# Graph network kernel: squares spread instead of values in the filter stage, spread by TensorE and seeded by ScalarE in the last one

### Which function is being tuned?

```python
# layer 1: filters made from the edge value e = adj[b,i,j]
g  = exp(coeff * (e - offsets)**2)                   # 64 radial functions
Wf = (ssp(g @ W1.T + b1) @ W2.T + b2) * A * A        # A = adj, so the square of the edge value
y  = einsum('bjf,bijf->bif', h @ Wa.T, Wf)           # then two small dense layers
# layer 3
pre = (h @ (W[:d] - W[d:]))[:, :, None] + (h @ W[d:])[:, None] + b
x   = x + max(relu(pre) * adj[..., None], axis=2)
```

### Which lines change?

Rows of squares are stored in DRAM beside the bf16 parts of the values. In the filter stage the one-hots are made by comparing squares with squares; they stay bf16 and gather three bf16 parts of the senders' features (`RPARTS`, made by ScalarE and POOL), VectorE multiplies the gathered rows, straight from PSUM, by the spread squares, and POOL does the sums over the slots. `AREP` has four buffers there, `GS` has one. In the last stage the values are no longer spread by DMA: the bf16 parts are loaded on 3 partitions, TensorE spreads them into banks 4 and 5, and ScalarE copies them out to `AREP`. The receivers' terms are added up once for each group (`PT`), and ScalarE writes them into the PSUM banks ahead of the gather, in place of six matmuls. VectorE keeps a running maximum over three steps and folds the slots after it.

The cores of the diff (waits and buffers of small work left out):

```diff
@@ SyncE, filter stage and last stage
-    sp.dma_start(ZB[k % 2][0:3, :], vb_rows[:, T, row_of(q), :])
+    for g in range(2):                       # load_parts: two row groups of 3 partitions
+        sp.dma_start(ZB[w][g * NG:g * NG + 3, :], vb_rows[:, T, row_of(q), g * GC:(g + 1) * GC])
...
 loads3(m, k):
+    sp.wait_ge(s_l3["spread"], due(n))
+    load_parts(T, q, u)
     sp.wait_ge(s_l3["z"], due(n - 1))
     sp.dma_start(OHB[u], ones_at[n])
-    sp.wait_ge(s_l3["mul"], due(n - 1))
-    sp.dma_start(AREP[u], va_rows[T, row_of(q), :].to_broadcast([128, EC]))
@@ GpSimd, filter stage
-    nc.gpsimd.tensor_tensor(plain(OHV[u]), plain(OHB[u]), by_slot(AA[v]...), ALU.mult).then_inc(s_l1["ohv"], 1)
+    pool.wait_ge(s_l1["prod"], j + 1)
+    nc.gpsimd.tensor_tensor(two, two, slots(M[w], q, 2, 4), ALU.add).then_inc(s_l1["half"], 1)
+    ...                                      # and the folds down to one slot, as VectorE had them
@@ VectorE, filter stage
+    dve.wait_ge(s_l1["wf"], j + 1)           # step k - 2
+    dve.wait_ge(s_l1["gs"], j + 1)
+    dve.wait_ge(s_l1["fold"], due(j - 1))
+    nc.vector.scalar_tensor_tensor(M[w], bank(3, 2), b2c, GS, ALU.add, ALU.mult).then_inc(s_l1["prod"], 1)
+    dve.wait_ge(s_l1["gath"], j + 1)         # step k - 1
+    dve.wait_ge(s_l1["prod"], due(j))
+    nc.vector.tensor_tensor(GS, bank(5, 2), AREP[(k - 1) % 4], ALU.mult).then_inc(s_l1["gs"], 1)
+    nc.vector.tensor_tensor(plain(OHB[u]), by_slot(AA[v]...), plain(rep), ALU.is_equal)   # step k + 1
@@ VectorE, last stage
-    dve.wait_ge(s_ar[w], SPREAD + (j - w) * 8 + 16)
+    dve.wait_ge(s_l3["rep"], j + 1)
-    nc.vector.scalar_tensor_tensor(M[w], bank(2 * w, 2), 0.0, AREP[w], ALU.max, ALU.mult)
+    nc.vector.scalar_tensor_tensor(out, bank(2 * w, 2), 0.0, AREP[w], ALU.max, ALU.mult)
+    if q < 6 and q % 3:
+        nc.vector.tensor_tensor(M[0], M[0], M[1], ALU.max).then_inc(s_l3["run"], 1)
+    if q % 3 == 2:
+        ...                                  # half and fold, once for three steps
@@ ScalarE, filter stage
-    nc.scalar.copy(GS[w], bank(5, 2)).then_inc(s_l1["gc"], 1)
@@ ScalarE, last stage
+    T, q, n = edge_step(m, k + 1)
+    if on(n) and q < 6:
+        act.wait_ge(s_l3["mul"], due(n - 1))
+        act.wait_ge(s_l3["ptc"], T + 1)
+        nc.scalar.copy(plain(bank(2 * ((k + 1) % 2), 2)), by_slot(PT[...], 2, 4)).then_inc(s_l3["seed"], 1)
+    T, q, n = edge_step(m, k)
+    if on(n):
+        act.wait_ge(s_l3["spread"], n + 2)
+        act.wait_ge(s_l3["mul"], due(n - 1))
+        nc.scalar.copy(AREP[k % 2], bank(4, 2)).then_inc(s_l3["rep"], 1)
@@ TensorE, filter stage
-    last = mm(bank(5 + g), g4(RS[v], (q // 3) * 2 + g), OHV[w][:, g * GC:(g + 1) * GC], start=True, stop=True)
+    for w3 in range(3):
+        for g in range(2):
+            last = mm(bank(5 + g), g4(RPARTS[v][:, w3], (q // 3) * 2 + g), OHB[w][:, g * GC:(g + 1) * GC],
+                      start=(w3 == 0), stop=True, skip_group_check=True)
@@ TensorE, last stage
+    T, q, n = edge_step(m, k + 1)
+    if on(n):
+        pe.wait_ge(s_z[u], SPREAD * 2 + (n - u) * 16 + 32)
+        pe.wait_ge(s_l3["rep"], due(n))
+        for g in range(2):
+            last = mm(bank(4 + g), onesb[g * NG:g * NG + 3, :], ZB[u][g * NG:g * NG + 3, :], start=True, stop=True)
+        last.then_inc(s_l3["spread"], 1)
     T, q, n = edge_step(m, k)
-    pe.wait_ge(s_l3["mul"], due(n - 1))
+    pe.wait_ge(s_o3[u], (n - u) * 8 + 16)
     if q < 6:
-        for g in range(2):
-            for w in range(3):
-                mm(bank(2 * u + g), g4(PARTS[v][:, w, 0, :], (q // 3) * 2 + g), by_slot(identb[:, :], 1, 4), ...)
-        pe.wait_ge(s_o3[u], (n - u) * 8 + 16)
+        pe.wait_ge(s_l3["seed"], T * 6 + (q + 1))
         for g in range(2):
             for w in range(3):
                 last = mm(bank(2 * u + g), g4(PARTS[v][:, w, 1, :], (q // 3) * 2 + g), OHB[u][...], start=False, ...)
```

More of the change, by code:

```diff
@@ L67, in active, with ahead @@
     return not isinstance(h, int) or 0 <= h < n
+def ahead(value):
+    return min(value, G) if isinstance(value, int) else value
 def group_steps(eng, body, depth, head=6):
@@ L79, in group_steps, with edge_steps, edge_step @@
         body(t, t % 2)
-def edge_steps(eng, body, lead, depth):
-    for k in range(-lead, 2 * STEPS):
+def edge_steps(eng, body, lead, depth, per=2):
+    for k in range(-lead, per * STEPS):
         body(0, k)
-    with eng.Fori(1, G // 2 - 1) as m:
-        for k in range(2 * STEPS):
+    with eng.Fori(1, G // per - 1) as m:
+        for k in range(per * STEPS):
             body(m, k)
[L90 to L96, removed]
+    for k in range(per * STEPS + depth):
+        body(G // per - 1, k)
+def edge_step(m, k, per=2):
+    return m * per + k // STEPS, k % STEPS, m * per * STEPS + k
 def with_lists(body, depth, lists, first, last, extra=0):
@@ L216, in build @@
         s_l1 = {n: sem(f"l1_{n}") for n in (
-            "cmp", "aa", "aav", "ohv", "z", "sq", "g", "pre", "ex", "ln", "wf", "gath", "gc", "prod", "half", "quarter", "fold", "vt", "vtc",
+            "cmp", "aa", "z", "sq", "g", "pre", "ex", "ln", "wf", "gath", "gs", "prod", "half", "quarter", "fold", "vt", "vtc",
             "un", "y")}
-        s_ar = [sem("values_spread0"), sem("values_spread1")]
+        s_ar = [sem(f"squares_spread{k}") for k in range(4)]
         s_z = [sem("radii_spread0"), sem("radii_spread1")]
@@ L235, in build @@
         s_vm = [sem(f"maps_stored{k}") for k in range(4)]
-        s_l3 = {n: sem(f"l3_{n}") for n in ("c1", "r1", "c2", "c3", "ptl", "z", "mul", "half", "quarter", "fold", "vt", "vtc", "un", "max", "tr", "x")}
+        s_l3 = {n: sem(f"l3_{n}") for n in ("c1", "r1", "c2", "c3", "ptl", "pt", "ptc", "seed", "spread", "rep", "z", "mul", "run", "half", "fold", "vt", "vtc", "un", "max", "tr", "x")}
         s_o3 = [sem("l3_one_hots0"), sem("l3_one_hots1")]
-        s_gl = {"adj": s_o3[0], "cap": s_l3["c1"], "pick": s_l3["mul"], "q": s_l3["z"], "pre": s_l3["un"],
+        s_gl = {"adj": s_o3[0], "cap": s_l3["half"], "pick": s_l3["mul"], "q": s_l3["z"], "pre": s_l3["un"],
                 "acc": s_l3["fold"], "x": s_l3["x"]}
         s_out = sem("out_stored")
-        s_flag = sem("flag_made")
         c = Carve()
@@ L268, in build @@
         TOPR = [c(GB * KEEP) for _ in range(2)]
+        ROWQ = [c(N), c(N)]
+        LROWQ = [c(N) for _ in range(4)]
         REST = [c(N) for _ in range(GB)]
@@ L283, in build @@
         c = Carve()
-        AREP = [c(EC) for _ in range(2)]
-        RS = [c(GC), c(GC)]
+        AREP = [c(EC) for _ in range(4)]
         BD = [c(GC), c(GC)]
@@ L300, in build @@
         ATV = [c(N), c(N)]
+        RPARTS = [c(3 * GC // 2, BF16).rearrange("p (k n) -> p k n", k=3) for _ in range(2)]
+        RREM = c(GC)
         c = Carve()
@@ L444, in batch, with load_parts @@
                       .then_inc(s_bt[v], 16)
-            batch(0, 0, 2)
-            def loads(m, k):
-                T, q, n = edge_step(m, k + 2)
+            batch(0, 0, 18)
+            def load_parts(T, q, w):
+                for g in range(2):
+                    sp.dma_start(ZB[w][g * NG:g * NG + 3, :], vb_rows[:, bass.ds(T, 1), row_of(q), g * GC:(g + 1) * GC]
+                                 .rearrange("w a e -> w (a e)")).then_inc(s_z[w], 16)
+            def loads(m, k):
+                T, q, n = edge_step(m, k, 4)
+                u, v = k % 2, (k // STEPS) % 2
+                if on(n):
+                    sp.wait_ge(s_l1["cmp"], n + 1)
+                    sp.dma_start(ones_at[bass.ds(n, 1), :, :].rearrange("a p e -> (a p) e"), OHB[u]).then_inc(s_oh[u], 16)
+                if q == 6 and active(T, G) and active(T + 1, G):
+                    sp.wait_ge(s_l1["un"], due(T))
+                    batch(T + 1, 1 - v, 18)
+                T, q, n = edge_step(m, k + 3, 4)
+                if on(n):
+                    sp.wait_ge(s_l1["gs"], due(n - 3))
+                    sp.sem_inc(s_passed, 1)
+                    sp.dma_start(AREP[(k + 3) % 4], va_rows[bass.ds(T, 1), row_of(q), :].to_broadcast([128, EC]))\
+                      .then_inc(s_ar[(k + 3) % 4], 16)
+                T, q, n = edge_step(m, k + 4, 4)
                 if on(n):
@@ L451, in loads @@
                     sp.sem_inc(s_passed, 1)
[L452 to L465, removed]
+                    load_parts(T, q, u)
+            edge_steps(sp, loads, 4, 0, 4)
             for u in range(2):
@@ L616, in lists @@
                     pool.wait_ge(s_ls["parts"], due(c))
-                    split(ROWV[u][rows, :], PART[u][rows, :, :], RESTP[rows, 0, :], c + max(0, e), s_ls["parts"])
+                    split(ROWV[u][rows, :], ROWQ[u][rows, :], PART[u][rows, :, :], RESTP[rows, 0, :], c + max(0, e), s_ls["parts"])
                 if active(e, G):
@@ L655, in _ @@
-            edge_steps(pool, edges1, 3, 0)
+                T, q, j = edge_step(m, k - 2)
+                w = k % 2
+                if on(j):
+                    pool.wait_ge(s_l1["prod"], j + 1)
```

(140 more changed lines are left out.)

223 lines of the change are left out of this document (91 added, 132 removed).

### What did one profiled run look like?

The page is one execution under the profiler, slowest core; times in us unless marked ns, Lnnn a source line. Parts: engine busy times, 40 slices in busy tenths (PEclk is TensorE's granted clock), DMA queues, the critical chain, the costliest instruction groups (busy, mean ns, idle before and its releaser), DMA issues. The chain is left out here.

```text
span 1528.0 us, 21168 instructions
## 1 busy us (share of the span) xinstructions
PE 1267.8 (83%) x4996; PEld 631.8 (41%) x5028; DVE 1161.1 (76%) x2395; ACT 788.5 (52%) x1196; POOL 585.0 (38%) x537
## 2 busy tenths in 40 slices
PE   3465553999999999999999659999658888888887
PEld 2354442333333333333333336544443444434443
DVE  4698883788888888888877567333537999999997
ACT  2344463788888888888888347533660101101010
POOL 0556554444454454544444232266331212112120
PEclk9667586999999999999999989999789999999999
DMA  9110212444454454545544000000016787777876
GB/s 242 34 34 23 65 52 70 159 164 169 158 171 159 167 165 161 170 157 170 171 163 154 1 1 0 0 1 0 0 36 226 241 267 246 259 249 238 263 250 199
DMA packets 119043, 208.41 MB, mean 136 GB/s; under 512 B 19444, under 2 KB 57208, under 8 KB 118984
## 3 DMA queue, kind: packets, MB, share of 16 engines
q1 hardware_dynamic: 116008, 203.15, 40.5%
q10 hardware_dynamic: 2976, 4.59, 1.1%
HBM read 165.32 MB, written 38.17 MB: 133 GB/s over the span
## 5 line engine op out<-in xcount | busy, mean ns | idle before, releaser
L649 POOL TENSOR_TENSOR WORK<-WORK 128x1024 f32<-128x1024 bf16 x96 | 206.0, 2145 | 262.9 <-DVE WORK L897 262.9
L1473 PE MATMUL PS<-WORK,WT 128*128 128x512 f32 x448 | 219.0, 611 | 0.0
L914 DVE SCALAR_TENSOR_TENSOR WORK<-PS,COLB,WORK 128x1024 f32<-128x1024 f32 x112 | 143.7, 1283 | 57.2 <-PE PS L1473 56.5
L1483 PE MATMUL PS<-WORK 128*128 128x512 f32 x384 | 182.1, 597 | 3.5 <-POOL WORK L649 3.5
L1076 DVE SCALAR_TENSOR_TENSOR WORK<-PS,WORK 128x1024 f32<-128x1024 f32 x112 | 136.7, 1221 | 35.3 <-PE PS L1653 13.5
L1648 PE MATMUL PS<-identb,WORK 128*128 128x512 bf16 x576 | 141.4, 382 | 23.6 <-DVE WORK L1076 13.7
L1653 PE MATMUL PS<-WORK 128*128 128x512 bf16 x544 | 138.0, 382 | 17.5 <-DMA WORK<-one_hots 15.2
L1153 ACT ACTIVATE WORK<-X,STAT 128x128 f32<-128x128 f32 (+1 forms) x256 | 105.4, 485 | 90.6 <-DVE STAT L779 89.9
L1212 ACT COPY WORK<-PS 128x1024 f32<-128x1024 f32 x112 | 113.3, 1012 | 74.3 <-PE PS L1483 65.6
L897 DVE TENSOR_TENSOR WORK<-AT,WORK 128x1024 bf16<-128x1024 f32 x96 | 119.5, 1245 | 31.0 <-DMA WORK<-neighbour_rows 30.3
L714 POOL TENSOR_TENSOR WORK<-YR,WORK 128x1024 f32<-128x1024 bf16 (+1 forms) x16 | 39.8, 2490 | 250.4 <-ACT WORK L1332 250.3
(11 more groups left out here) (211 smaller groups left out, 2201.5 us busy)
## 6 DMA issues: line engine op xcount, KB each, us to landing
WORK<-neighbour_rows SPq DMA_DIRECT2D x224, 512.0 KB, 4.0
one_hots<-WORK SPq DMA_DIRECT2D x112, 256.0 KB, 2.1
WORK<-one_hots SPq DMA_DIRECT2D x112, 256.0 KB, 3.8
WORK<-adj_dram SPq DMA_DIRECT2D x32, 256.0 KB, 3.2
WORK<-YR SPq DMA_DIRECT2D x16, 256.0 KB, 3.8
out_dram<-X SPq DMA_DIRECT2D x16, 256.0 KB, 4.4
late_maps<-WORK SPq DMA_DIRECT2D x16, 192.0 KB
WORK<-late_maps SPq DMA_DIRECT2D x32, 64.0 KB, 3.1
```

Of the source, the lines that this page charges most:

```text
L649: nc.gpsimd.tensor_tensor(plain(OHV[u]), plain(OHB[u]), by_slot(AA[v][:, (q // 3) * 256:(q // 3 + 1) * 256], 2, 4), ALU.mult).then_inc(s_l ...
L914: nc.vector.scalar_tensor_tensor(M[w], bank(3, 2), b2c, GS[w], ALU.add, ALU.mult).then_inc(s_l1["prod"], 1)
L1473: last = mm(bank(3 + g), WT[:, W2, :], SP[w][:, g, :], start=True, stop=True)
L1483: last = mm(bank(5 + g), g4(RS[v], (q // 3) * 2 + g), OHV[w][:, g * GC:(g + 1) * GC], start=True, stop=True)
```

### How fast was the old version?

| | us |
|---|---|
| time, median of 3 runs | 1534.04 (1533.53 to 1540.7) |
| the profiled execution's own time | 1529.74 |
| its span | 1528.0 |
| TensorE (PE) busy | 1267.8 (83%) |
| VectorE (DVE) busy | 1161.1 (76%) |
| ScalarE (ACT) busy | 788.5 (52%) |
| GpSimd (POOL) busy | 585.0 (38%) |

### Faster or slower?

The edit cost 18.7% of the run time.

The changed kernel takes 1822.51 us (median of 4 runs, 1819.64 to 1825.07) against 1533.78 us for the kernel before in the same comparison: ratio 1.1874, 95% interval 1.1829 to 1.1919. The profiled execution has a span of 1822.7 us.

What follows compares the result with a forecast made beforehand. TensorE was to bound the first stage, a loop through VectorE, ScalarE and TensorE the last. 1534 - 53 (first stage) + 208 (loop) + 20 (clock) = 1709 us; predicted 1705 us, range 1610 to 1790, slower 0.89.

Steps and rivals of the forecast that it cites:

- the ring: Last stage: multiply, seed, copy, spread and gather wait on one another in turn; 5.5 us a step, 208 us more over 16 groups.
- Filter stage, 53 us saved: First stage, bound by TensorE: a step falls from 5.13 to about 4.65 us, 112 x 0.47 = 53 us saved.
- The radii matmuls: First stage, TensorE: these matmuls, now on different rows, cost perhaps 0.1 us less a step.
- The sums on POOL and the third VectorE operation: First stage: three VectorE operations of about 1.25 us and POOL's adds fit into about 4 us; TensorE keeps the order.
- Last stage, the new loop: Last stage: ScalarE's copy waits behind its seed, TensorE's spread precedes the gather, the next multiply needs the gather; 208 us more.
- The size of the loop, 5.5 us a step and 36.3 us for a group of seven: Last stage: multiply 1.22, seed 1.01, copy 1.01, spread 0.4, gather 1.52, handovers 0.3; seven steps 36.3 us against 23.3.
- the virtual one: Last stage: the step of each seven-step group with 24 short matmuls, put at about 6.8 us.
- The step ahead of it: Last stage: the step before the virtual one, with no seed ahead of it, put at about 2 us.
- The clock, 20 us: Last stage: TensorE, busy little over a third of each step, gets a lower granted clock, stretching matmuls by about 20 us.
- a kernel without the ring: Last stage: seed and copy do not wait behind the multiply, 3.33 us a step or less, kernel about 1475 us; faster 0.09.

### Why the prediction had the direction and the ring right, and came out too low

The main cause of the measured 289 us is the order of two ScalarE instructions in the last stage. The copy of the spread values of step k stands behind the seed for step k+1, and that seed waits for VectorE's multiply of step k-1; TensorE puts the next spread, which needs that copy, ahead of the gather. So multiply, seed, copy, spread and gather run one after the other in every step. With the two ScalarE instructions swapped, and nothing else, the kernel took 1501.5 us instead of 1822.5. TensorE's clock, which fell because the ring leaves TensorE waiting, is 104 us or more of it.

- **Filter stage, 53 us saved: nearly right.** It gave 46 us (569.2 to 522.8 us between the first and the last multiply). The gather came out as read: 100.5 us over 67 steps, 1.50 us instead of 1.88. The radii matmuls were to gain 0.1 us from their new rows and gained nothing, 398 ns a matmul before and after. The sums on POOL and the third VectorE operation stayed out of the way: TensorE is busy 394 of 400 us in this stage.
- **Last stage, the new loop: right.** The prediction said that the multiply, the seed, the copy, the spread and the gather would follow one another in every step. Cut at two different places, the ring gave way both times: the copy ahead of the seed on ScalarE brought the stage from 700 to 385 us, the spread behind the gather on TensorE to 440 us.
- **The size of the loop, 5.5 us a step and 36.3 us for a group of seven: right at the full clock, in part by errors that cancel.** With filler matmuls in TensorE's idle time, at a granted clock of 0.95, a group took 596.2 / 111 x 7 = 37.6 us on the mean, and 36.0 us where no matmul was slow. In that group the five ordinary steps took 5.2 to 5.3 us instead of 5.5 and the virtual one 6.5 instead of 6.8. The step ahead of it, which has no seed, took 3.25 us instead of 2: matmuls that are made once for each group stand in it (1.6 us), and the prediction had left them out.
- **The clock, 20 us: this step failed.** The prediction took matmul times at the full clock and added 20 us for the idle TensorE. Without the fillers the stage ran at a granted clock of 0.69 (1150 to 1750 us), a gather of six matmuls took 2.46 us instead of 1.52, and a group 44.2 us. With fillers the kernel took 106 us less (1716 us), so the term is at least 104 us, by the last stage alone, and not 20; the group of 36.0 us makes it about 130, an estimate. It was too small because the clock was taken for a small correction, while here nothing hides a slow matmul: gather, spread and the short matmuls of the virtual step all lie in the ring, and what they lose lengthens it in full. TensorE was busy for 54% of the stage and not for little over a third, as its matmuls took longer. The page before had the digits: in slices 1 to 6, where TensorE was about half idle too, the granted clock was 0.5 to 0.8. A rough estimate comes near it: a group has 6 x 1.52 us of gathers, 2.8 us of short matmuls in the virtual step (as one such step of the kernel before took them) and 7 x 0.4 us of spreads, 14.7 us in all; at the measured clock of 0.69 they would take 21.3 us, which is 6.6 us more a group and 106 us in 16 groups.
- **The sum and the range.** Between the two profiled executions, of 1528.0 and 1822.7 us, the filter stage gave 46 us, the last stage cost 330 us (226 that stayed with the fillers and 104 that the fillers took away), and the stretches before, between and behind the two cost 11 us (-6, +16 and +2), which the prediction put at nothing. The sum of 1709 us was short by 84 us for the clock, 18 us for what stayed in the last stage, 7 us for the filter stage and 5 us for the rest (the 11 us less the 6 by which its base of 1534 us lies above 1528.0). The clock's 84 us alone, added to the sum, give 1793 us, above the range's end of 1790.

The Trainium skill's page "TensorE: Matmul & The Clock Gate" (HAM oscillation — how this bites in real kernels) describes a loop whose bursts of matmuls are shorter than the waits between them, so that each burst starts at the low clock. This trace agrees in part. Behind 3.40 us of waiting one spread took 0.60 us and the gather behind it 2.74, where a gather took 1.5 us in the filter stage, and 58 of the 70 gathers that the timeline has whole took over 2.6 us. But 8 took less than 1.5 us, and behind another 3.40 us the spread took 0.39 us, its length at the high clock.

With the ring cut by the swap on ScalarE the last stage took 385 us, still 14 us more than before, where the prediction had 3.33 us a step or less and about 1475 us for a kernel without the ring. So the running maximum, the six matmuls saved and the 512 KB less of DMA in each step brought no net gain there. VectorE waited for TensorE for 53 of 300 us, the granted clock of the stage was 0.92 against 1.00 before, and 15 of 64 running maxima were held up by POOL, 19.9 us in all. How much of the 14 us comes from each was not separated.

### What carries over to other kernels?

Where an engine gets two jobs of different steps, write down for each what it waits for and what stands behind it in the same queue. The job that waits for the latest event goes last: here a copy whose data lay ready waited behind a seed that needed the multiply, and the order cost 321 us.

Where a new chain leaves TensorE idle for most of a step, price the matmuls in the chain at the clock that the trace shows in stretches with similar pauses, not at the one of the stage as it was, and add the difference in full for each of them.

If every engine of a stage is idle for about half of it or more, look for a ring in the waits (each group's idle time names the next one) before looking at any operation.

### What did the runs show of the hardware?

- Useless work made the kernel faster: ten matmuls of 512 columns in five of seven steps raised the granted clock from 0.66 to 0.95 in the same stretch (1150 to 1450 us) and took 106 us off.
- Pauses of nearly the same length did not always end alike: of 95 spreads behind 2.9 to 3.5 us of waiting in the last stage 63 were slow (over 0.55 us for two matmuls) and 28 ran at full speed (0.39 us).
- ScalarE writes 128x1024 float32 from SBUF into PSUM in 1017 ns, about as fast as it copies the same size out (1007 ns).
- Two matmuls with 3 rows each, into different partitions of one bank, cost the same with both on rows 0 to 2 and with one of them on rows 64 to 66: 398 ns each in the filter stage, and 0.40 us for the two together.
- VectorE's multiply with one operand in PSUM took 1.22 us beside a busy POOL, while its maximum of two SBUF operands took up to 2.77 us instead of 1.22: each of the 15 that overlapped a POOL instruction of 2.13 us ended 1.07 to 1.08 us after it.
